# Second mixer of a two-layer image model: where the 32-token pair products stand in TensorE's step

**Profile.** How to read it: one execution, slowest core, us unless ns; L and a number is a source line. 1 busy time by engine, 2 the same in 40 slices (tenths; PEclk the granted TensorE clock), 3 DMA queues, 4 the chain that set the end, 5 groups by cost and what they waited for, 6 DMA issues and landing times.

```text
span 2089.3 us, 65444 instructions
## 1 busy us (share of the span) xinstructions
PE 1775.4 (85%) x25822; PEld 1421.7 (68%) x25822; DVE 1566.3 (75%) x5079; ACT 1109.1 (53%) x2201; POOL 1266.6 (61%) x1338
## 2 busy tenths in 40 slices
PE   4877840899999839999999999999999918999997
PEld 2756630677777637888777777787787616777776
DVE  6688662567777657788989898988899745777775
ACT  2434200677777645555554554555454206777775
POOL 3247757378877714545475655666565573777776
PEclk9776665899999969999999999999999758999999
DMA  9310004465555470000000000000000024555554
GB/s 150 92 58 31 32 30 140 126 200 177 192 182 190 157 121 3 3 3 3 3 11 11 10 9 11 10 12 11 9 11 12 13 105 132 183 190 186 192 186 138
DMA packets 95413, 174.31 MB, mean 83 GB/s; under 512 B 53256, under 2 KB 66550, under 8 KB 95108
## 3 DMA queue, kind: packets, MB, share of 16 engines
q10 hardware_dynamic: 21312, 102.00, 14.7%
q1 hardware_dynamic: 56516, 41.86, 8.9%
q0 software_dynamic: 17280, 26.26, 3.7%
HBM read 134.71 MB, written 36.72 MB: 82 GB/s over the span
## 4 chain that ended last, share of the span: by engine, by line
PE 53%; DVE 23%; issue 9%; POOL 6%; ACT 5%; DMA 3%; ACTq 0%; SPq 0%; DVEq 0%; POOLq 0%
PE ps L1091 9%; PE ps L1092 9%; PE ps L1093 9%; PE ps L1172 6%; POOL rows L605 4%; PE ps L1207 3%; PE ps L1221 2%; DMA rounded<-weights_by_expert 2%; PE ps L1131 2%; PE ps L1059 2%; ACT rounded L884 2%; PE ps L1103 1%; PE ps L1243 1%; PE ps L1062 1%; PE ps L1218 1%
## 5 line engine op out<-in xcount | busy, mean ns | idle before, releaser
L1091 PE MATMUL ps<-rounded 97*128 97x512 f32 (+4 forms) x952 | 387.3, 407 | 12.0 <-DMA rounded<-weights_by_expert 7.5
L1092 PE MATMUL ps<-rounded 97*128 97x512 f32 (+4 forms) x952 | 370.2, 389 | 0.0
L1093 PE MATMUL ps<-rounded 97*128 97x512 f32 (+4 forms) x952 | 369.9, 389 | 0.0
L1172 PE MATMUL ps<-rounded 128*128 128x224 f32 (+1 forms) x2256 | 351.0, 298 | 4.4 <-ACT rounded L884 4.4
L863 ACT ACTIVATE rounded<-ps 128x512 fp32r<-128x512 f32 (+1 forms) x444 | 259.7, 585 | 167.0 <-PE ps L1093 159.1
L1172 PEld LDWEIGHTS ps<-rounded 128*128 128x128 f32 x2256 | 305.4, 199 | 39.7 <-issue 11.0
L1913 DVE TENSOR_TENSOR rounded<-arena,rounded 128x512 fp32r<-128x512 f32 (+1 forms) x296 | 216.7, 732 | 140.5 <-ACT arena L864 140.5
L627 POOL TENSOR_TENSOR rounded<-arena,rounded 128x512 fp32r<-128x512 f32 (+1 forms) x148 | 185.6, 1254 | 155.2 <-ACT arena L864 150.8
L864 ACT ACTIVATE arena<-ps 128x512 f32<-128x512 f32 (+1 forms) x444 | 260.1, 586 | 0.0
L693 POOL TENSOR_TENSOR w<-arena,consts 128x384 f32<-128x384 f32 x128 | 107.5, 840 | 219.0 <-DVE arena L1383 219.0
L1091 PEld LDWEIGHTS ps<-rounded 97*128 97x128 f32 (+2 forms) x952 | 167.3, 176 | 64.4 <-issue 11.7
(11 more groups left out here) (334 smaller groups left out, 3751.5 us busy)
## 6 DMA issues: line engine op xcount, KB each, us to landing
rounded<-weights_by_expert ACTq DMA_DIRECT2D x148, 673.0 KB
arena<-rows SPq DMA_DIRECT2D x68, 208.0 KB, 2.6
residual<-in_x SPq DMA_DIRECT2D x16, 384.0 KB, 7.4
weights_by_expert<-rounded SPq DMA_DIRECT2D x8, 672.0 KB, 3.5
residual<-after_ffn SPq DMA_DIRECT2D x12, 384.0 KB, 7.2
w<-in_w SPq DMA_DIRECT2D x4, 576.0 KB
rows<-arena SPq DMA_DIRECT2D x11, 208.0 KB, 8.6
after_ffn<-arena POOLq DMA_INDIRECT x142
```

Of the source, the lines that this page charges most:

```text
L1091: pe.matmul(dst, left[0], right[0], start=start, stop=False)
L1092: pe.matmul(dst, left[1], right[0], start=False, stop=False)
L1093: return pe.matmul(dst, left[0], right[1], start=False, stop=stop)
L1172: pe.matmul(dst[:, 0:w], x3[:, x_part, n, slot, tokens], wtap[:, w_part, n, y + 1, 0:w], start=(y == 0 and n == x_part == w_part == 0), st ...
```

**Starting point.**

| | before |
|---|---|
| median of 3 runs | 2085.31 us (2072.84 to 2090.67) |
| profiled execution, its own time | 2091.23 us |
| its span | 2089.3 us |
| TensorE clock granted, mean | 0.893 of full |
| PE busy | 1775.4 us, 85% |
| PEld busy | 1421.7 us, 68% |
| DVE busy | 1566.3 us, 75% |
| POOL busy | 1266.6 us, 61% |
| ACT busy | 1109.1 us, 53% |

**Reference program.**

```python
L = jnp.exp(segsum(A))                                            # decay between the tokens of a chunk
Y_diag = jnp.einsum('bclhn,bcshn,bhcls,bcshp->bclhp', Cm, Bm, L, X)
decay_states = jnp.exp(A_cumsum[:, :, :, -1:] - A_cumsum)
states = jnp.einsum('bclhn,bhcl,bclhp->bchpn', Bm, decay_states, X)
...
Y_off = jnp.einsum('bclhn,bchpn,bhcl->bclhp', Cm, states, state_decay_out)
Y = (Y_diag + Y_off).reshape(b, seqlen, h, p)
```

**Modification.**

`pairs` is cut in two. The pair products, with their waits for `m` and `bt`, are issued behind the scan of the same step; the decay sums, with the wait for `r`, keep their place behind the transposes and the projection.

```diff
                     pe.matmul(bank(4)[pb, NH * SIDE:NH * SIDE + SIDE], bt[of, c % 2, i % Q, :], ct[of, c % 2, i % Q, :], start=True, stop=True)
 
+            def pair_sums(g, i):
                 pe.wait_ge(s["r"], g * SIDE + (i + 1))
                 pe.matmul(bank(4)[:, 0:NH * SIDE], later, rr[:, i % Q, :, :].rearrange("p a b -> p (a b)"), start=True, stop=True).then_inc(s["d_pe"], 1)
...
                 if (i := row(g, r, 7)) is not None:
                     scan(g, i)
+                if (i := row(g, r, 5)) is not None:
+                    pairs(g, i)
                 if (q := quad(g, r, 5)) is not None:
                     z_columns(g, q, 1)
                 if (k := quad(g, r, -T_AHEAD)) is not None:
...
                 if (c := quad(g, r, U_LAG + 1)) is not None:
                     u_columns(g, c, 1)
                 if (i := row(g, r, 5)) is not None:
-                    pairs(g, i)
+                    pair_sums(g, i)
```

**Outcome.** Slower: a run takes 0.88% more time than it did.

| | before | after |
|---|---|---|
| median of 12 runs | 2082.79 us (2072.84 to 2090.67) | 2098.60 us (2091.68 to 2109.04) |
| ratio of the two | 1 | 1.0088, 95% interval 1.0064 to 1.0113 |
| profiled execution, its own time | 2091.23 us | 2091.37 us |
| its span | 2089.3 us | 2089.3 us |
| TensorE clock granted, mean | 0.893 | 0.886 |

The kernel became slower by about 16 us. The two profiled executions have the same span by chance: that of before is at the slow end of its runs, that of after at the fast end. So the traces are compared step by step and wait by wait, and not by their spans.

The account below looks back on a forecast made before the run. TensorE was taken to bound the second mixer (457 of 480 us busy). Saving 0.15 us in each of 128 steps gives 19 us, three quarters kept, 14 us: 2085 - 14 = 2071 us, range 2052 to 2091.

Parts of the forecast that it names:

- What TensorE saves by the new neighbours: Second mixer, pair products moved behind the scan: gap and pair time saved, 0.15 to 0.25 us back, net 0.15 us a step.
- That the saving reaches the end: Second mixer: of 19 us saved over 128 steps, three quarters, 14 us, remain; part is lost where TensorE waits for VectorE.
- That the earlier place is met: Behind the scan: the mask product of the row before ended 0.8 us before the last state load in the step shown.
- The six waits of 6.8 us in the profile of before: TensorE's waits for the mask product of the row before, six cases, 6.8 us; claimed to grow.
- The way to the other side: Mask wait comes ahead of projections and transposes that hid it; some 40 steps lose 0.9 us each, about 2102 us.

**Why the prediction was wrong.**

The forecast was 2071 us, 12 to 14 us faster than before, with a range of 2052 to 2091; the kernel takes 2098.6 us, 0.88% (0.64 to 1.13) slower than before.

The main cause: in seven of the 128 steps the mask product of the row before ends late after the last state weights are loaded (1.8 to 3.5 us in the profile of before, 0.9 to 3.5 us in the changed kernel's), because VectorE comes out of three small routing instructions that take 2.5 to 3.7 us together. At the old place the gate columns and transposes ran meanwhile; at the new one TensorE stands idle for up to 3.1 us in one piece, and its clock then drops from 2.4 to 1.2 GHz, for 6.8 us behind four of the seven when these steps alone are moved. Moving the pair products in these seven steps alone cost 0.86% (0.51 to 1.21), as much as the whole change (2100.8 us); moving them in the other 121 alone cost 0.28% (0.01 to 0.56). With the products moved in the seven, and TensorE kept busy with idle products during the same wait, 0.19% was left (-0.07 to 0.44).

Point by point:

- **What TensorE saves by the new neighbours.** Predicted 0.15 us a step, with the gap before the pair products and their own time saved and 0.15 to 0.25 us given back at the new place. Measured 0.30 to 0.33 us in each kind of step: next to nothing was given back. The direction was right and the term was half of what it should be. The Trainium skill states on its page TensorEngine Tiling (Array Packing), section "Key Properties", that changing the tiling mode drains TensorE; the trace agrees, as the idle gap of 0.18 us stood at that change and went with it.
- **That the saving reaches the end.** Predicted that three quarters of it do, as TensorE bounds the mixer. This step failed. With the early place in three steps of four the kernel took 2082.8 us against 2082.7 before (ratio 0.9987 to 1.0031), with 96 x 0.32 = 31 us less for TensorE to do. In the whole change, in stretches without routing and without half clock, four steps went from 25.7 to 25.1 us, not by the 1.3 us saved. What took it back is in its profile: TensorE's wait for VectorE's time steps, ahead of the running sums, rose from 12.1 to 18.9 us, and idle pieces of over 1 us inside the scan, which no semaphore ends, from 1.6 to 9.8 us; another wait fell from 11.9 to 0.9. TensorE was busy for 95% of that part and VectorE for 82%. That VectorE's chain of work is nearly as long as TensorE's is argued from the wait that grew, and how much each of these took back the runs do not separate.
- **That the earlier place is met.** This is the step that decided the sign, and it failed, in a few of the 128 steps. It was read from one step, in which the mask product ended 0.8 us before the last state load. That step is of the kind with a number divisible by four, where the mask ends on average 1.1 us before the last state load (steps 15 to 127). In the next kind (1 modulo 4) it ends 0.6 us after it on average, and that mean comes from seven of its steps: in the seven routing steps the mask ends 1.8 to 3.5 us after, in the rest of the kind 0.1 us before.
- **The six waits of 6.8 us in the profile of before.** The prediction said that these would grow, and gave no price for it. Four of the six, some 6 us of the 6.8, stood at four of the seven routing steps. With the change the wait was 20.0 us, 12.1 of it in the seven.
- **The way to the other side.** It named the right mechanism, the wait coming ahead of the work that hid it, and priced it at 40 steps of 0.9 us, 2102 us. The sum came near by luck, as the terms did not: it is not 40 steps of 0.9 us but seven, which lose 3.5 us where the wait is 3.1 us, 1.6 of it as wait and 1.9 as half clock, and the clock was in no term. With the products moved in the seven alone, the four steps from each took 3.8 us more at most and 17.5 us more together, by the two profiles; 19 were measured.
- **The clock.** The profile of before showed it: PEclk has digits of 9 throughout the mixer, and the granted clock was 0.95 there, but 1.00 in the stretch from 842 to 944 us, where TensorE was busy throughout (in the changed kernel it was 1.00 there, too, with TensorE busy for 99.2 of 102 us). The Trainium skill says of it, on its page TensorE: Matmul & The Clock Gate, in the section "Part 1: The HAM clock gate (the "warmup" mystery)", that "the default state is throttled, and activity releases the throttle". The trace agrees: the clock was 0.84 to 0.89 in three groups of four steps with 2.6 to 3.1 us idle in one piece, and 1.00 in the same groups with idle products in its place.

A rest stays open. With the early place everywhere but in the seven steps the kernel was still 0.28% (0.01 to 0.56) slower than before, with waits of up to 2.1 us for the mask in other steps (the longest in step 37) and 75 us at half clock instead of 58, counted over rows 8 to 120 of the scan. Two causes stand side by side, and neither was tried: these smaller waits, and the idle pieces inside the scan that no semaphore ends. In the changed kernel 30.6 us of the half clock begin in, or within 2 us behind, five such pieces. They are not needed for the main loss: with the products moved in the seven steps alone there were none over 1 us, and 19 us were lost.

A first attempt to price the clock missed: one idle product of 0.73 us in each of the 32 steps 1 modulo 4 took half clock from 99 to 72 us and yet gave 2106 us; in most of these steps there was no wait as long as the product.

**What to carry to other kernels.**

A group of work that carries a semaphore wait is hidden or exposed by what stands in front of it: before moving it up, read when its releaser ends in every kind of step, the rare ones first (here one in sixteen), not in one step and not as a mean. A wait of 6.8 us in total, six times, in the profile of before was the mark of the place: four of the six stood at steps that cost the time.

Idle time of TensorE can cost more than its length. Here a wait of 1.8 us with 1.4 us of work ahead of it left the clock at 1.00 in three places, and the same wait in one piece of 3.1 us was followed by some 6.8 us at half clock. That is no safe length: elsewhere in the kernel before, 1.8 us of idle time (1139.0 to 1140.8 us) went with half clock, too (stretch, its length, busy time of each engine; the third number from the end is the granted clock):

```profile
1140.30:1147.10 6.80, 6.33 (x32) 5.31 (x33) 4.73 (x26) 1.06 (x2) 4.06 (x6) 0.50 0.06 18
```

And an engine that is 95% busy can have its own work cut without any gain: here by 0.32 of 6.7 us in three steps of four. The likely reason, another engine's chain beside it, was not tested alone.

**What the runs showed of the hardware.**

- Idle products of 128x128 by 128x256, six in each of seven waits (18.3 us together, the longest 3.1 us), which compute nothing that is used, made the kernel 17.6 us faster (2100.8 to 2083.2 us).
- The pair products of a step (eight instructions) between two groups that use the whole array cost 0.3 us more there than behind a group in the same tiles: 0.18 us idle before them and 0.20 us for them, of which next to nothing came back at the new place.
- The last of VectorE's routing instructions on 16 numbers in each partition took 2.15 us in five of its eight cases in the kernel before and 0.175 us in the fastest; in two of the others it was the instruction before it that took long (1.42 and 2.90 us). GpSimd ran tensor operations in the same time. Here is the kernel before, start and length:

```profile
1073.93 0.86 POOL L693 TENSOR_TENSOR w<-arena,consts 128x384 f32<-128x384 f32 x1
...
1074.13 2.15 DVE L1467 TENSOR_SCALAR w<-w 128x16 f32<-128x16 f32 x1
...
1074.76 1.49 POOL L699 TENSOR_TENSOR arena<-arena 128x768 f32<-128x768 f32 x1
```

It ends where GpSimd's second one ends, within 0.03 us. In each of the seven cases ahead of the seven steps, here and in the changed kernel, the longest of the three routing instructions ended 0.03 to 0.04 us after such an operation of GpSimd; in the eighth case none ran nearby, and the three took 0.6 us together. Whether the one holds up the other was not tried; if so, it is GpSimd that makes the mask late.
- The kernel before takes 2070 to 2090 us in different runs, and the mean granted clock tends to go with it: 0.900 to 0.903 in the four fastest of 23 runs, 0.892 and 0.893 in the two slowest.
